# Expert activations made transposed, with the gates spread over partitions through a DRAM scratch

## What was changed

The expert products swap their operands, so that the activations come out with the expert's rows on the partitions and the tokens along the free axis, directly in `hiddenT`. The nine transposes and three copies per sample are gone. The gates now have to vary along the partitions: VectorE transposes `combine` in blocks of 32, four stores put it in a DRAM scratch of 16x128, and two loads with a broadcast bring it back as `combine_spread` (128x8x128, 512 KB). GpSimd multiplies with that tile. All tables of places are new; that of GpSimd in the loop is shown, the others are cut.

```diff
-        choice, chosen, total, combine = both("choice", E0N), both("chosen", E0N), both("total", 3), both("combine", E0N)
+        choice, chosen, total, combine = both("choice", E0N), both("chosen", E0N), both("total", 3), both("combine", 2 * E0N)
         act_t, act_g = sb("act_t", BANK), sb("act_g", BANK)
-        hidden = sb("hidden", CHUNKS * P)
+        combineT, combine_spread = sb("combineT", 2 * E0N), sb("combine_spread", E0N // 2, P)
         hiddenT = both("hiddenT", CHUNKS, P)
...
         POOL_AT = {
-            "second.root_bo": (35,), "second.mask_k": (36,), "before.mask_k": (41,),
-            "second.normalise": (46, 59, 62, 68,), "before.normalise": (65, 66, 68, 75,), "finish.x_bo": (42,),
-            "finish.root": (53,), "finish.combine": (76, 79,), "second.root3": (70,), "second.fill": (35,),
-            "before.root": (41,),
+            "second.root_bo": (1,), "second.mask_k": (52,), "before.mask_k": (59,),
+            "second.normalise": (63, 64, 73, 76,), "before.normalise": (72, 73, 76, 77,), "finish.x_bo": (50,),
+            "finish.root": (67,), "finish.combine": (78, 79,), "second.root3": (78,), "second.fill": (48,),
+            "before.root": (56,),
         }
         HEAD_PE_AT = {
...
+            def spread_combine(p):
+                sp.wait_ge(combineT_ready, p + 1)
+                for q in range(GROUPS):
+                    rows = slice(32 * q, 32 * q + E0N)
+                    sp.dma_start(combine_d[:, 32 * q:32 * q + 32], combineT[rows, :]).then_inc(combine_stored, 16)
+                sp.wait_ge(combine_stored, 16 * GROUPS * (p + 1))
+                pairs_d = combine_d.rearrange("(k e) t -> e k t", e=2)
+                for e in range(2):
+                    half = slice(64 * e, 64 * e + 64)
+                    sp.dma_start(combine_spread[half, :, :], pairs_d[e].unsqueeze(0).broadcast_to([64, E0N // 2, P])).then_inc(combine_loaded, 16)
...
                 load_mask(c - 1)
+                spread_combine(c - 1)
...
-            def transpose_hidden(p, i, last):
-
-                if i < 2:
-                    pe.wait_ge(hidden0_scaled, 2 * p + i + 1)
-                pe.wait_ge(hidden0_ready, 3 * p + (i + 1 if last else 3))
-                if i > 0 and not last:
-                    pe.wait_ge(hiddenT_copied, 3 * p + i)
-                for k in range(4 * i, min(4 * i + 4, CHUNKS)):
-                    end = turn(finish_bank(i, last)[:, P * (k - 4 * i):P * (k - 4 * i + 1)], hidden[:, P * k:P * (k + 1)], ident)
-                end.then_inc(hiddenT_ready, 1)
-
             def project_down(p):
-                pe.wait_ge(hiddenT_copied, 3 * p + 3)
+                pe.wait_ge(hidden0_scaled, 2 * p + 2)
+                pe.wait_ge(hidden0_ready, 3 * p + 3)
                 a = AT["w2"][0]
                 for k in range(CHUNKS):
                     end = mm(bank[0][:, 0:P], hiddenT[0][:, k, :], W[:, a + P * k:a + P * (k + 1)],
@@ -742,18 +743,22 @@
                 else:
                     pe.wait_ge(hidden0_ready, 3 * p + i)
                 a = AT["w1"][0] + BANK * i
-                mm(bank[0][:, :], xnT[0][:], W[:, a:a + BANK], start=True, stop=True).then_inc(gate_up_ready, 1)
+                for k in range(GROUP):
+                    made = mm(bank[0][:, P * k:P * (k + 1)], W[:, a + P * k:a + P * (k + 1)], xnT[0][:], start=True, stop=True)
+                made.then_inc(gate_up_ready, 1)
 
             def up_linear(p, i, last):
                 if not last:
                     pe.wait_ge(swish_ready, 3 * p + i + 1)
                 a = AT["w3"][0] + BANK * i
-                mm(finish_bank(i, last)[:, :], xnT[0][:], W[:, a:a + BANK], start=True, stop=True).then_inc(up_ready, 1)
+                for k in range(GROUP):
+                    made = mm(finish_bank(i, last)[:, P * k:P * (k + 1)], W[:, a + P * k:a + P * (k + 1)], xnT[0][:], start=True, stop=True)
+                made.then_inc(up_ready, 1)
 
             def up_shared(p, last):
                 pe.wait_ge(swish_ready if last else hidden0_ready, 3 * p + 2)
-                mm(bank[0][:, 0:P], xnT[0][:], field("w1s"), start=True, stop=True)
-                mm(bank[0][:, P:2 * P], xnT[0][:], field("w3s"), start=True, stop=True).then_inc(shared_up_ready, 1)
+                mm(bank[0][:, 0:P], field("w1s"), xnT[0][:], start=True, stop=True)
+                mm(bank[0][:, P:2 * P], field("w3s"), xnT[0][:], start=True, stop=True).then_inc(shared_up_ready, 1)
...
-            def copy_hiddenT(p, i, last):
-                act.wait_ge(hiddenT_ready, 3 * p + i + 1)
-                m = min(4, CHUNKS - 4 * i)
-                activation(hiddenT[0][:, 4 * i:4 * i + m, :], by(finish_bank(i, last)[:, 0:P * m], P),
-                           ACT.Copy).then_inc(hiddenT_copied, 1)
...
                 weigh_chosen(p, 0, 0, lambda k: step(5 + k), E0N, 4)
+                dve.wait_ge(combine_ready[0], p + 1)
+                v.transpose(out=combineT[:], in_=combine[0][:]).then_inc(combineT_ready, 1)
...
-                v.scalar_tensor_tensor(out=hidden[:, BANK * i:BANK * i + n], in0=act_g[:, 0:n], scalar=0.5, in1=lin,
-                                       op0=ALU.mult, op1=ALU.mult).then_inc(hidden0_ready, 1)
+                v.scalar_tensor_tensor(out=hiddenT[0][:, 4 * i:4 * i + n // P, :], in0=by(act_g[:, 0:n], P), scalar=0.5,
+                                       in1=by(lin, P), op0=ALU.mult, op1=ALU.mult).then_inc(hidden0_ready, 1)
...
-                    pool.wait_ge(combine_ready[0], p + 1)
+                    pool.wait_ge(combine_loaded, 32 * (p + 1))
                     pool.wait_ge(hidden0_ready, 3 * p + i + 1)
-                    part = by(hidden[:, BANK * i:BANK * (i + 1)], UP // E0N)
-                    n = E0N // 2
-                    g_.tensor_tensor(part, part, across(combine[0][:, n * i:n * (i + 1)], UP // E0N),
-                                     ALU.mult).then_inc(hidden0_scaled, 1)
+                    part = hiddenT[0][:, 4 * i:4 * i + 4, :]
+                    g_.tensor_tensor(part, part, combine_spread[:, 4 * i:4 * i + 4, :], ALU.mult).then_inc(hidden0_scaled, 1)
...
```

More of the change, by code:

```diff
@@ L50, with build @@
 FIRST = AT["ones"][1]
-def build(nc, x_d, ctxT_d, mask_d, w_d, out_d):
+def build(nc, x_d, ctxT_d, mask_d, w_d, out_d, combine_d):
     B = x_d.shape[0]
@@ L332, in build @@
         PE_AT = {
[L333 to L337, removed]
@@ L338, in build @@
-            "finish.down": (79,), "second.x_T": (3,), "second.qkv": (5,), "second.scores": (9,),
-            "second.P_T": (33, 39, 40, 42,), "second.P_v": (48,), "second.out": (50,), "second.xn_T": (57,),
-            "second.logits": (59,), "second.up": (60, 61, 62,), "second.down": (75, 77, 79,),
+            "core.Av_turned": (5,), "before.x_T": (9,), "before.qkv": (11,), "before.scores": (21,),
+            "before.A_T": (46, 48, 54, 55,), "before.colsum_T": (66,), "before.scale": (72,),
@@ new lines, in build @@
+            "before.gram": (72, 73, 74, 76, 78, 79,), "finish.u_E": (1, 6, 9, 21,), "finish.u_turned": (4, 8, 18,),
+            "finish.out": (24,), "finish.xn_T": (32,), "finish.logits": (37,), "finish.up_gate": (39, 50,),
+            "finish.up_linear": (44, 66,), "finish.up_shared": (68,), "finish.down": (75,), "second.x_T": (4,),
+            "second.qkv": (5,), "second.scores": (9,), "second.P_T": (33, 40, 45, 48,), "second.P_v": (51,),
+            "second.out": (53,), "second.xn_T": (59,), "second.logits": (62,), "second.up": (62, 67, 68,),
@@ L341, in build @@
+            "second.down": (71, 72, 73,),
         }
         ACT_AT = {
[L343 to L347, removed]
@@ L348, in build @@
-            "second.relu": (58, 59, 69,),
+            "core.AvT": (4,), "core.Av_kept": (51,), "before.x_T": (7,), "before.q_k": (15,),
+            "before.exp": (28, 34, 40, 42,), "before.A_T": (43, 53, 54, 58,), "finish.u_E": (0, 3, 11,),
+            "finish.xn_T": (30,), "finish.gate_exp": (40,), "finish.tanh": (40, 54, 70,), "second.x_T": (3,),
+            "second.k": (3,), "second.exp": (12, 19, 22, 23,), "second.P_T": (37, 43, 47, 48,), "second.P_v": (51,),
+            "second.xn_T": (59,), "second.gate_exp": (60,), "second.relu": (63, 66, 67,),
@@ L356, in build @@
[L356 to L359, removed]
+            "before.norm_stats": (1,), "before.v": (13,), "before.max": (22, 30, 32, 33,),
@@ new lines, in build @@
+            "before.inverse_sum": (33, 35, 48, 49,), "before.colsum": (49, 53, 59, 62,), "before.colmax": (67,),
+            "before.scale": (72,), "before.E_first": (74, 75, 76, 77, 78, 79,), "finish.u_turned": (1, 3, 15,),
+            "finish.X": (19,), "finish.x1": (25,), "finish.logits": (34,), "finish.swish": (41, 61, 73,),
+            "finish.linear": (47, 63,), "finish.linear_shared": (75,), "finish.gate_groups": (45,),
+            "finish.gate_experts": (47,), "finish.x2": (78,), "second.norm_stats": (0,), "second.q_v": (3,),
@@ L360, in build @@
```

(84 more changed lines are left out.)

30 lines of the change are left out of this document (11 added, 19 removed).

## The program it belongs to

```python
x = x + _L0_xattn_ref(_layernorm(x), ctx, ctx, ...)   # iterative inverse, 16 heads
# first layer's experts, h = _layernorm(x)
weights, idx = _gate(h, w_gate)                       # grouped top-k, 4 of 16
combine = (jax.nn.one_hot(idx, E, dtype=x.dtype) * weights[..., None]).sum(1)
g = jax.nn.silu(jnp.einsum('th,efh->tef', h, w1_e))
u = jnp.einsum('th,efh->tef', h, w3_e)
routed = jnp.einsum('tef,ehf,te->th', g * u, w2_e, combine)
x = x + routed + _swiglu(h, w1_s, w3_s, w2_s)
x = x + _L1_xattn_ref(_layernorm(x), ctx, ctx, mask, ...)
x = x + _L1_ffn_ref(_layernorm(x), ...)               # 8 experts, 2 of them
```

## Where the time went without the edit

| | |
|---|---|
| time, median of 3 | 1120.14 us (1119.88 to 1121.04) |
| the profiled execution | 1120.05 us, span 1118.3 us |
| TensorE busy over the span | 1091.9 us (98%) |
| VectorE, ScalarE, GpSimd busy | 804.5, 716.8, 334.6 us |
| TensorE busy from 917.5 to 985.0 us | 67.47 of 67.50 us |
| TensorE busy from 1060 to 1090 us | 23.79 of 30.00 us |
| granted TensorE clock, whole span | 0.995 of full speed |
| gates of sample 13 (`combine`), in the last full loop pass, written by VectorE from | 959.44 us, 0.23 us long |

### Profiler output for the unedited kernel

How to read it: one execution, slowest core, us unless ns; L and a number is a source line. 1 busy time by engine, 2 the same in 40 slices (tenths; PEclk the granted TensorE clock), 3 DMA queues, 4 the chain that set the end, 5 groups by cost and what they waited for, 6 DMA issues and landing times.

```text
span 1118.3 us, 30070 instructions
## 1 busy us (share of the span) xinstructions
PE 1091.9 (98%) x10822; PEld 997.1 (89%) x10822; DVE 804.5 (72%) x2384; ACT 716.8 (64%) x2194; POOL 334.6 (30%) x524
## 2 busy tenths in 40 slices
PE   7999999999999999999999999999999999999886
PEld 6998989899898989989898998989899898998666
DVE  3557678687777868777787777778777786876665
ACT  3757494775849567484856849486584957747433
POOL 3202231522423142241414324141332315213231
PEclk9999999999999999999999999999999999999989
DMA  4000000000000000000000000000000000000000
GB/s 155 8 4 9 4 9 4 12 1 13 0 2 10 0 12 0 9 3 2 10 0 12 0 5 8 2 10 0 12 0 5 8 0 11 0 9 1 4 2 5
DMA packets 14155, 10.15 MB, mean 9 GB/s; under 512 B 3616, under 2 KB 13856, under 8 KB 13984
## 3 DMA queue, kind: packets, MB, share of 16 engines
q1 hardware_dynamic: 14112, 9.57, 2.8%
HBM read 8.52 MB, written 1.05 MB: 9 GB/s over the span
## 4 chain that ended last, share of the span: by engine, by line
PE 90%; DVE 6%; issue 2%; ACT 1%; POOL 1%; DMA 0%; POOLq 0%; DVEq 0%; ACTq 0%
PE core_bank L589 26%; PE core_bank L591 23%; PE layer_bank L601 6%; PE pre_bank L665 5%; PE layer_bank L854 3%; PE layer_bank L841 3%; PE layer_bank L733 3%; PE layer_bank L745 3%; PE layer_bank L823 2%; DVE S L1271 2%; PE pre_bank L641 2%; PE layer_bank L751 2%; PE layer_bank L630 2%; PE pre_bank L810 1%; PE layer_bank L726 1%
## 5 line engine op out<-in xcount | busy, mean ns | idle before, releaser
L591 PEld LDWEIGHTS core_bank<-F,EE 128*128 128x128 f32 x2560 | 319.1, 192 | 37.0 <-issue 34.6
L591 PE MATMUL core_bank<-F,EE 128*128 128x128 f32 x2560 | 347.4, 277 | 0.6 <-DVE F L1044 0.6
L589 PE MATMUL core_bank<-E_work 128*128 128x128 f32 x2048 | 259.7, 277 | 0.0
L589 PEld LDWEIGHTS core_bank<-E_work 128*128 128x128 f32 x2048 | 243.4, 192 | 12.9 <-issue 12.5
L916 ACT ACTIVATE EE<-core_bank 128x512 f32<-128x512 f32 x320 | 190.2, 609 | 59.0 <-PE core_bank L589 58.4
L1044 DVE SCALAR_TENSOR_TENSOR F<-E_work,core_bank 128x512 f32<-128x512 f32 x256 | 172.4, 680 | 69.3 <-ACT EE L916 69.0
L920 ACT ACTIVATE E_work<-core_bank 128x512 f32<-128x512 f32 x256 | 145.3, 601 | 20.2 <-PE core_bank L591 18.5
L1355 POOL TENSOR_TENSOR A<-A,rinv 128x512 f32<-128x512 f32 x64 | 66.5, 1040 | 129.7 <-DVE rinv L1073 129.7
L926 ACT ACTIVATE P<-S,negmax 128x128 f32<-128x128 f32 x240 | 92.8, 391 | 15.2 <-DVE negmax L1275 15.2
L1330 POOL TENSOR_TENSOR rstd_q<-mv_q,const_eps 128x1 f32<-128x1 f32 x15 | 2.9, 190 | 306.8 <-DVE mv_q L1052 306.8
L1100 DVE SCALAR_TENSOR_TENSOR E_first<-pre_bank,neg_scale,packed 128x128 f32<-128x128 f32 x244 | 71.4, 344 | 14.7 <-PE pre_bank L665 14.7
(11 more groups left out here) (267 smaller groups left out, 2126.5 us busy)
## 6 DMA issues: line engine op xcount, KB each, us to landing
packed<-weights_dram SPq DMA_DIRECT2D x1, 3577.0 KB, 13.8
x_pre<-x_dram SPq DMA_DIRECT2D x16, 64.0 KB, 1.7
ctxT_pre<-ctxT_dram SPq DMA_DIRECT2D x16, 64.0 KB, 1.8
x_post<-x_dram SPq DMA_DIRECT2D x16, 64.0 KB, 1.7
ctxT_post<-ctxT_dram SPq DMA_DIRECT2D x15, 64.0 KB, 1.8
out_dram<-x SPq DMA_DIRECT2D x15, 64.0 KB, 1.5
packed<-weights_dram SPq DMA_DIRECT2D x1, 387.0 KB, 3.7
mask_post<-mask_dram SPq DMA_DIRECT2D x15, 16.0 KB, 1.8
```

What stands on the lines that cost most here:

```text
L589: last = mm(out, src[:, hd, :], src[:, hd, :], start=True, stop=True)
L591: last = mm(out, EE[:, hd, :], F[:, hd, :], start=True, stop=True)
```

## Expected

Away from the two ends TensorE was taken as the bound, so removed work comes off the time unless a new wait replaces it. Sum: 1120.1 - 13 (loop) + 3 (end) = 1110 us, range 1104 to 1119.

## On the chip

Faster: a run takes 1.3% less time than it did.

The changed kernel took 1104.3 us (median of 4, 1102.59 to 1110.08) beside 1120.09 us: the ratio is 0.9866, with a 95% interval of 0.983 to 0.9903. The profiled execution took 1103.86 us, with a span of 1102.0 us. It is faster by 15.8 us, where 10 were forecast; 1104.3 us is 0.3 us above the lower end of the forecast range.

What follows compares the result with a forecast made beforehand.

Steps and rivals of the forecast that it cites:

- TensorE's work: Per sample in the loop: nine transposes removed, 0.99 us, less 0.13 us for splitting four products, leaving 0.86 us less.
- The loop's sum: Over 15 samples, the 0.86 us less TensorE work per sample takes about 13 us off the time.
- The reordering: Every loop pass: reordered queues make TensorE wait 1.2 us, 18 us over 15 passes, giving 1128 us; slower 0.10.
- The trip: Gates through DRAM in a loop pass: store about 2 us, load 4 us, GpSimd's products 2.1 us; there is room.
- The end: Last sample: 6 us of transfers and 2.1 us of scaling are exposed; with queue and semaphore gaps, 3 us added.

## Looking back

### Why the prediction had the direction right and the size too small

**TensorE's work, right.** The prediction took TensorE as the bound and counted nine transposes (0.99 us) less the splitting of four products (0.13 us), 0.86 us per sample. The trace after shows 0.98 less 0.14, 0.84 us. With the nine transposes put back and nothing else, a pass took 65.71 us in place of 64.73 us, and the kernel 1121.3 us in place of 1104.3 us; 12.6 us of that were in 13 passes, the rest at the two ends. The shorter chain between the engines, without ScalarE's copies, gave nothing beyond the work: with the old order and a tile that was there early, a pass was 0.64 us under that of the kernel before.

**The loop's sum, too small; this is the step that failed.** It put 13 us on the loop, as if only the work would leave, and gave the new order of the queues a price only as a risk. A steady pass went from 66.12 to 64.73 us, 1.39 us. The missing 0.55 us is the new order: gaps of 0.05 to 0.19 us between TensorE's records were 1.90 us per pass before and 1.29 us after. Three runs show that they go with the order. With the old loop order they were 2.10 us, and 2.06 us when the tile also came early, though the transposes were gone; with the new order and the transposes put back they were 1.29 us. Which of the moved pieces closes which gap is not shown. They weren't seen because the page and the windows of the profile gave TensorE as 67.47 of 67.50 us busy, and a busy time made of modelled ends covers short gaps. Over 13 steady passes this is about 7 us, more than the 5.7 us by which the forecast was short.

**The reordering, rightly named as the strongest risk.** The prediction named waits from the reordered queues as the way to a slower kernel. Here the order helped, but two runs show how near that risk was. With all four loop tables of the old order, the changed structure took 1124.9 us: 20.6 us over the changed kernel, and 0.35% slower than the kernel before. Of the 1.2 to 1.6 us per pass about 0.8 us are the small gaps, and 0.5 to 0.8 us a wait of TensorE that comes of the tile's landing: GpSimd's two products then ran beside VectorE's gate for the second layer, and a VectorE operation over 8 columns took 0.99 us, one over 64 columns 1.06 us, where the changed kernel had 0.38 us (the median) and 0.17 us. TensorE then waited for VectorE's tile F, which the core reads. With the same order, and a tile loaded early from the weights in place of the gates, the wait was gone and the kernel took 1112.2 us. With GpSimd's loop order alone put back it took 1149.4 us: TensorE waited 2.3 us in each pass for a part of A, the attention weights, which GpSimd now made after another layer's normalisation. The order that the change brings is thus part of its mechanism.

The stretched operations are those that read two SBUF tensors; VectorE's F, with one operand in PSUM, kept its 0.68 us beside a product, and a one-input operation over 8 columns its 0.16 us. By the Trainium skill, SBUF — State Buffer, section "SBUF: two separate sides", VectorE and GpSimd share a pair of ports under an exclusive lock: a VectorE operation with two SBUF inputs and a GpSimd operation that reads SBUF both need it, and whichever starts first has it for its whole instruction. The trace agrees: with all four old tables in the loop, the 8-column operation that began at 570.82 us, behind a product begun at 570.51 us that lasted 1.28 us, ended at 571.81 us.

**The trip, hidden in the loop, right; its parts too short.** The prediction gave store and load 6 us. From the gates' transpose to the first product it was 7.6 us in the loop (812.11 to 819.69 us) and 8.2 us at the end, as the loads are issued 2.7 to 3.3 us after the stores, not 2. With the trip made twice, and the tile some 7.5 us later, the steady pass stayed at 64.73 us. It wasn't free in the first pass with an expert step, which no second layer covers: there it added 4.3 us, a pass that the prediction didn't treat by itself.

**The end, 3 us foreseen and 2.9 us found: in part luck.** From the last core result to the end it was 74.88 us before and 77.82 us after. The prediction let the last sample's gates come when they came before, and the down projection some 3 us later. From the gates to the down projection it took 11.4 us in place of 6.6 us, 4.8 us more: the trip was longer than 6 us, and GpSimd's products took 1.46 us each in place of 1.04 us, at which the sum had left them. But the last pass's new order had the gates ready 2.4 us earlier after the last core result (27.4 in place of 29.8 us), so that the down projection began only 2.5 us later (38.8 in place of 36.4 us). With the last sample's tile loaded early from the weights it began at 37.2 us, so 1.7 us of the 2.5 are the trip; the other 0.8 us are the new order of the last pass, in which VectorE had the second part of the activations ready 3.0 us later than before (35.7 in place of 32.7 us). That kernel took 1103.4 us, no measurable gain beside 1104.3 us.

TensorE then worked on the down projection at the lower of its two clock levels, 1.2 GHz, after it had been idle for most of 3 us:

```profile
1060.00:1063.00 3.00, 0.38 (x4) 0.19 (x2) 2.61 (x4) 0.91 (x3) 2.93 (x2) 0.93 0.03 8
1063.00:1067.00 4.00, 3.94 (x22) 3.94 (x23) 0.98 (x3) 0.00 (x0) 0.01 (x1) 0.62 0.00 0
```

These are lines of the windows of the changed kernel: the stretch, its length, the busy time of TensorE, its weight loads, VectorE, ScalarE and GpSimd, then the granted clock (0.93 and 0.62 of full speed as means; it was 0.50 from 1063 to 1066 us). Later stretches have falls of the clock too, in other places in each run, and how much of the 2.9 us is the clock's is not settled: the same last pass took 75.7 us in another run.

**The main cause, outright.** The kernel is faster because each pass of the loop is bound by TensorE's queue and that queue lost 1.39 us. Of the 16.2 us between the profiled spans, 13 loop passes give 17.4 us. 10.9 us of these are TensorE's own work: 0.84 us times 13, where the 0.98 us of the transposes came back in full when they were put back, and the 0.14 us of the splitting are read from the two traces. The other 6.5 us are gaps in TensorE's queue that the new order closes (with the old order and the tile early, a pass still took 65.48 us and had 2.06 us of gaps). The two ends together give 1.2 us back. One part of them is again the loop's order: the last pass's core part took 55.1 us with the new tables in the loop, also with the transposes put back, and 57.3 us with all four old ones. The first pass with an expert step went the other way, 55.4 and 53.5 us, so the order seems to move work from one side of the measured point to the other.

### What to carry to other kernels

In a kernel whose bounding engine looks fully busy, sum the distances between the starts of its records by kind: what stands above the steady distance is time that another order may give back, and that the busy share doesn't show. A change that moves work between engines has to be judged with an order made for it: here the same structure took 1104, 1125 or 1149 us with three orders. Before placing a GpSimd operation beside VectorE's, look at what VectorE reads at that time. Give a longer trip through DRAM its room in the first and the last pass, not only in a steady one.

### What the runs showed of the hardware

- A GpSimd product over 128x512 float32 took 1.04 us with gates broadcast along the free axis, 1.27 us with a full tile as second operand, and up to 1.71 us beside VectorE's squares of the second layer's activations, which read SBUF for both inputs.
- The contention goes both ways: three such VectorE squares took 2.88 us at the end beside GpSimd's products, and 1.49 us before.
- A wait of TensorE costs more than itself when the granted clock falls after it. With the trip made twice, TensorE waited 2.4 us in the first pass with an expert step, and 18 records behind it took 3.38 us in place of 2.17 us. With GpSimd's old order such a wait of 2.3 us stood in each pass, and the clock fell in seven of 13. By the Trainium skill, TensorE: Matmul & The Clock Gate, section "Part 1: The HAM clock gate", the engine's clock is at half its rate, 1.2 GHz, when it has been idle; the traces agree, with a granted clock of 0.50 of full speed from 125.9 to 129.2 us in the first of these runs, though six of the 13 passes in the other had the wait and no fall.
- A change from products with 128 columns of weights to those with 32, and back, cost 0.09 and 0.10 us in TensorE's queue in a steady pass, with the old order and with the new.
